# ScalarE forms inverse roots by logarithm and exponential, and GpSimd multiplies for two of sixteen scan units

**Profile.** How to read it: one execution, slowest core, us unless ns; L and a number is a source line. 1 busy time by engine, 2 the same in 40 slices (tenths; PEclk the granted TensorE clock), 3 DMA queues, 4 the chain that set the end, 5 groups by cost and what they waited for, 6 DMA issues and landing times.

```text
span 577.4 us, 6481 instructions
## 1 busy us (share of the span) xinstructions
PE 498.6 (86%) x1555; PEld 240.2 (42%) x1555; DVE 546.2 (95%) x1004; ACT 375.4 (65%) x663; POOL 470.0 (81%) x446
## 2 busy tenths in 40 slices
PE   4889679867887999889997999989997999888892
PEld 3334224323343445354443545354444544344661
DVE  6599999999999999989999999999999999999686
ACT  2977763778458655947677846957676756561573
POOL 6187886798689968799898999899898997978543
PEclk9989999999999999979999999989997999799997
DMA  4251231123212322122221131212222222100001
GB/s 98 56 188 53 99 119 70 42 75 110 74 73 75 105 78 67 43 73 76 74 92 56 59 111 49 84 67 91 74 91 75 64 97 68 65 1 0 20 18 38
DMA packets 27589, 41.43 MB, mean 72 GB/s; under 512 B 5718, under 2 KB 19232, under 8 KB 27552
## 3 DMA queue, kind: packets, MB, share of 16 engines
q1 hardware_dynamic: 26752, 40.75, 21.5%
q10 hardware_dynamic: 800, 0.27, 0.2%
HBM read 38.65 MB, written 2.36 MB: 71 GB/s over the span
## 4 chain that ended last, share of the span: by engine, by line
PE 38%; DVE 20%; issue 17%; ACT 14%; POOL 8%; DMA 1%; DVEq 0%; ACTq 0%; POOLq 0%
PE y_ps L1470 14%; DVE h L1120 11%; PE w_ps L1337 7%; ACT decay L854 5%; DVE bu_ps L1112 4%; POOL prod L654 3%; PE w_ps L1402 2%; PE w_ps L1423 2%; PE w_ps L1451 2%; PE b_ps L1461 2%; POOL hm L641 2%; PE y_ps L1395 1%; DVE st L1026 1%; ACT L854 1%; PE w_ps L1379 1%
## 5 line engine op out<-in xcount | busy, mean ns | idle before, releaser
L654 POOL TENSOR_TENSOR prod<-h,csb 128x1024 f32<-128x1024 f32 x128 | 301.6, 2358 | 45.0 <-issue 29.3
L1470 PE MATMUL y_ps<-prod,ident 128*128 128x512 f32 x512 | 248.4, 611 | 2.1 <-DVE yg L1057 1.1
L854 ACT ACTIVATE decay<-dt,nega 128x512 f32<-128x512 f32 x256 | 168.1, 715 | 9.1 <-DVE h L1120 8.8
L1470 PEld LDWEIGHTS y_ps<-prod,ident 128*128 128x128 f32 x512 | 100.6, 197 | 90.2 <-issue 82.5
L1112 DVE TENSOR_TENSOR bu_ps<-b_ps,dx 128x512 f32<-128x512 f32 x128 | 86.5, 676 | 2.7 <-PE b_ps L1461 2.1
L1112 DVE TENSOR_TENSOR b_ps<-b_ps,dx 128x512 f32<-128x512 f32 x128 | 88.0, 688 | 0.3 <-POOL dx L598 0.3
L1120 DVE TENSOR_TENSOR_SCAN h<-decay,carry,bu_ps 128x512 f32<-128x512 f32 x64 | 81.3, 1271 | 0.0
L1120 DVE TENSOR_TENSOR_SCAN h<-decay,carry,b_ps 128x512 f32<-128x512 f32 x64 | 80.3, 1254 | 0.0
L1120 DVE TENSOR_TENSOR_SCAN h<-decay,bu_ps 128x512 f32<-128x512 f32 x64 | 77.4, 1210 | 0.1
L1461 PE MATMUL b_ps<-S,sel 99*128 99x512 bf16 x126 | 50.1, 398 | 30.6 <-DVE h L1120 29.0
L1120 DVE TENSOR_TENSOR_SCAN h<-decay,b_ps 128x512 f32<-128x512 f32 x64 | 76.4, 1194 | 0.0
(11 more groups left out here) (222 smaller groups left out, 672.2 us busy)
## 6 DMA issues: line engine op xcount, KB each, us to landing
csb<-c_rows SPq DMA_DIRECT2D x64, 512.0 KB, 3.6
xa<-in_L_attn_x_dram SPq DMA_DIRECT2D x8, 256.0 KB, 5.0
xres<-in_L_attn_x_dram SPq DMA_DIRECT2D x8, 256.0 KB, 4.7
out_dram<-ob SPq DMA_DIRECT2D x6, 256.0 KB, 2.5
out_dram<-ob SPq DMA_DIRECT2D x4, 128.0 KB, 1.8
win_n<-in_L_attn_W_in_dram ACTq DMA_DIRECT2D x1, 256.0 KB, 4.2
c_rows<-coef SPq DMA_DIRECT2D x8, 32.0 KB, 1.6
w<-in_L_ffn_W_dram SPq DMA_DIRECT2D x3, 48.0 KB
```

Source lines behind the costliest of these rows:

```text
L654: last = nc.gpsimd.tensor_tensor(prod[:, u % RING, :, :], h[:, u % RING, :, :], cbc, ALU.mult)
L854: nc.scalar.activation(decay[:, place, i, :], dt[:, par, i, :], ACT.Exp, scale=nega[:, i, u:u + 1]).then_inc(s["decay_ready"], 1)
L1470: last = nc.tensor.matmul(y_ps[i][:, :], ident[:, :], prod[:, u % RING, i, :], start=(u == 0), stop=(u == NS - 1))
```

**Starting point.**

| | before |
|---|---|
| median of 3 runs | 582.58 us (579.87 to 582.81) |
| the profiled execution's own time | 579.15 us |
| its span | 577.4 us |
| DVE busy | 546.2 us (95%) |
| PE busy | 498.6 us (86%) |
| POOL busy | 470.0 us (81%) |
| ACT busy | 375.4 us (65%) |
| mean granted clock of PE | 0.965 of full |

**Task.**

```python
def ssm(x, ...):                       # after a layernorm
    xn = x * rsqrt(mean(x * x) + EPS) * g
    x_s, z = split(xn @ W_in.T)
    xc = silu(conv(x_s) + conv_b)
    B_coef, C_coef, log_dt = split(xc @ W_x.T)
    dt = softplus(log_dt @ W_dt.T + b_dt)
    A_bar = exp(dt[..., None] * -exp(A_log))
    Bu = dt[..., None] * B_coef[:, :, None, :] * xc[..., None]
    # for each time step: h = A_bar * h + Bu ; y = einsum('bds,bs->bd', h, C_coef)
    return x + ((y + xc * D) * silu(z)) @ W_out.T

def ffn(x, ...):                       # after a layernorm
    xm = mix(x, mix_kernel)            # three neighbouring tokens
    stacked = einsum(einsum(xm, W1) + b1, W2) + b2      # nine paths
    idx = argmax(tanh(xm @ Wo1 + bo1) @ Wo2 + bo2)
    return layernorm(x + stacked[idx]) * gamma + beta

x = x + layernorm(ssm(layernorm(x)))
x = x + layernorm(ffn(layernorm(x)))
```

**Modification.** The inverse roots of the five norms in the chunks' pieces move from POOL's power operation to ACT: a Ln with the epsilon as bias, an Exp with scale -0.5, a Copy with scale -1 for the negated mean, and four one-column Copies for the product of both. ACT's function tables are now loaded by explicit instructions at the pieces that change them. For the units numbered 6 and 11 (counted from 0) PE no longer spreads B and DVE no longer multiplies: SyncE stores the two rows of B to DRAM and loads each back broadcast over 128 partitions into SBUF, POOL multiplies it by dx into the place of h, and DVE scans in place. The decays of these units go to the two PSUM banks that would have held the products, and ACT forms them one unit later in its order, behind the decay of the following unit. The inverse roots of the tail (half chunks) stay as they are. The diff, cut to its core (the other hunks declare buffers and semaphores, restate the order for the head and the last chunk, and add waits on the new store); of its three cuts from PLAN the first is of ACT, the second of POOL, the third of SyncE:

```diff
+PUS = (6, 11)
+MAIN = "natural_log_exp_and_others"
+TANH = "exp_and_others"
+SILU = "silu_and_others"
+SOFTPLUS = "softplus_and_others"
+ROOTS = "roots"
 
...
+        b_one = sb("b_one", [128, T])
+        b_row = nc.dram_tensor("b_row", (2, len(PUS), T), F32, kind="Internal").ap()
...
         PER = dict(a_rstd=3, a_zx=2 * HALVES, a_zxc=HALVES, a_zs=HALVES, a_dt=HALVES, a_dx=HALVES,
-                   b_ready=NS, bu_ready=NS * HALVES, decay_ready=NS * HALVES,
+                   pool_bu=len(PUS), b_ready=NS - len(PUS), bu_ready=(NS - len(PUS)) * HALVES, decay_ready=NS * HALVES,
                    scanned=NS * HALVES, prod_ready=NS, y_added=NS,
...
                 eng.wait_ge(s[name], value)
 
+
+        def spread_before(u):
+
+            return u - sum(v < u for v in PUS)
+
+        def wait_b(eng, n, u):
+
+            eng.wait_ge(s["b_ready"], n * (NS - len(PUS)) + spread_before(u) + 1)
+
+        def wait_bu(eng, n, u, k):
+
+            eng.wait_ge(s["bu_ready"], (n * (NS - len(PUS)) + spread_before(u)) * HALVES + k)
+
+        def wait_decay(eng, n, u, k):
+
+            turn = u + 1 if u in PUS else u - 1 if u - 1 in PUS else u
+            eng.wait_ge(s["decay_ready"], (n * NS + turn) * HALVES + k)
 
...
@@ -234,18 +260,18 @@
                 ["w1_1"],
                 ["w1_2", "c1_xs"],
                 ["zx0"],
-                ["c2_ohT", "c2_n4"],
-                [],
-                ["zx1", "mask_0", "a_norm"],
+                ["c2_ohT", "c2_grs", "c2_n4"],
+                [],
+                ["zx1", "mask_0", "a_rstd", "a_norm"],
                 ["silu_x", "silu_z"],
-                ["mask_1", "c1_n"],
+                ["mask_1", "c1_rs", "c1_n"],
                 ["mask_2", "coef", "hi"],
                 ["a_xT"],
                 ["mid"],
-                ["c1_xf"],
+                ["c1_xrs", "c1_xf"],
                 ["c1_xfT", "dt_act"],
                 ["c2_xm"],
-                ["c2_n3"],
+                ["c2_rs", "c2_n3"],
...
@@ -268,18 +294,18 @@
             ],
             "pool": [
                 [],
-                ["c2_grs"],
-                [],
-                ["a_rstd"],
+                [],
+                [],
+                ["pool_bu0"],
                 ["c2_out"],
-                ["c1_rs", "hm_0"],
+                ["hm_0"],
                 [],
                 ["c1_x1", "hm_1"],
                 ["rem1", "hm_2"],
-                ["c1_xrs"],
+                ["pool_bu1"],
                 ["S"],
                 [],
-                ["c2_rs"],
+                [],
                 ["dx"],
...
@@ -287,11 +313,11 @@
             "sync": [
                 [],
                 ["c_load3"],
-                [],
+                ["b_load0"],
                 ["c_load4"],
                 ["c2_out"],
                 ["c_load5"],
-                [],
+                ["b_load1"],
                 ["c_load6"],
                 ["c_store"],
...
+                    sp_.dma_start(b_row[par, k:k + 1], coef[u:u + 1, :]).then_inc(s["b_stored"], 16)
+
+            def b_load(k):
+                def piece_(n, par):
+                    sp_.wait_ge(s["b_stored"], 16 * len(PUS) * (n + 1))
+                    wait(sp_, "pool_bu", n, k)
+                    sp_.dma_start(b_one[:, :], b_row[par, k:k + 1].broadcast_to([128, T])).then_inc(s["b_loaded"], 16)
+                return piece_
 
             def c_load(k):
                 def piece_(n, par):
...
             pool.wait_ge(s["vec_const"], 1)
 
-            def a_rstd(n, par):
-
-                wait(pool, "a_mv", n)
-                wait(pool, "a_xr", n - 1)
-                if n == 1:
-                    pool.wait_ge(s["first_xr"], 1)
-                wait(pool, "c1_xs", n - 4)
-                nc.gpsimd.tensor_scalar(nm[:, 0, :], mv[:, 0, :, 0], -1.0, None, ALU.mult)
-                nc.gpsimd.tensor_scalar(vv[:, 0, :], mv[:, 0, :, 1], 1.0 + EPS_RMS, EPS_LN * EPS_RMS, ALU.mult, ALU.add)
-                nc.gpsimd.tensor_scalar(vv[:, 1, :], mv[:, 0, :, 1], EPS_LN, None, ALU.add).then_inc(s["a_rstd"], 1)
-                wait(pool, "a_rstd", n, 1)
-                nc.gpsimd.tensor_tensor(roots[:, n % 4], vv[:, :, :], mhalf[:, :, :], ALU.pow).then_inc(s["a_rstd"], 1)
-                wait(pool, "a_rstd", n, 2)
-                nc.gpsimd.tensor_tensor(nb[:, 0, :], nm[:, 0, :], roots[:, n % 4, 0, :], ALU.mult).then_inc(s["a_rstd"], 1)
-
...
                 wait(pool, "b_ready", n - 2)
                 nc.gpsimd.tensor_tensor(S[:, par, :], rem1[:, :], mib[:, :], ALU.subtract).then_inc(s["a_S"], 1)
+
+            def pool_bu(k):
+                u = PUS[k]
+
+                def piece_(n, par):
+                    pool.wait_ge(s["b_loaded"], 16 * (len(PUS) * n + k + 1))
+                    wait(pool, "a_dx", n)
+                    wait_unit(pool, "prod_ready", n, u - RING)
+                    nc.gpsimd.tensor_tensor(h[:, u % RING, :, :], dx[:, par, :, :],
+                                            b_one[:, :].unsqueeze(1).broadcast_to([128, HALVES, T]), ALU.mult)\
+                        .then_inc(s["pool_bu"], 1)
+                return piece_
 
             def dx_(n, par):
                 wait(pool, "a_silu", n, 1)
...
             act.dma_start(cw[:, :, :], conv_w.rearrange("(h p) k -> p h k", p=128)).then_inc(s["win_loaded"], 16)
+            loaded = [""]
+
+            def tables(name):
+
+                serves = {MAIN: (MAIN, TANH), TANH: (TANH,), SILU: (SILU,), SOFTPLUS: (SOFTPLUS,), ROOTS: (MAIN,)}[name]
+                if loaded[0] not in serves:
+                    nc.scalar.preload_act_table_set(serves[0])
+                    loaded[0] = serves[0]
+
+            tables(ROOTS)
             act.wait_ge(s["front_loaded"], 16 * N_FRONT)
             nc.scalar.activation(aexp[:, :, :], alog[:, :, :], ACT.Exp).then_inc(s["aexp_ready"], 1)
+            act.wait_ge(s["vec_const"], 1)
+
+            def root(sem_mv, sem_rs, sem_used, i):
+                def piece_(n, par):
+                    dst = roots[:, n % 4, 0, :] if i == 0 else rs[:, i, :]
+                    wait(act, sem_mv, n)
+                    wait(act, sem_rs, n - 1)
+                    wait(act, sem_used, n - 1)
+                    if i == 0:
+                        if n == 1:
+                            act.wait_ge(s["first_xr"], 1)
+                        wait(act, "c1_xs", n - 4)
+                    tables(ROOTS)
+                    nc.scalar.activation(lv[:, i, :], mv[:, i, :, 1], ACT.Ln, bias=eps[:, 0:1])
+                    if i == 0:
+                        nc.scalar.activation(lv[:, NORMS, :], mv[:, i, :, 1], ACT.Ln, bias=eps[:, 1:2],
+                                                    scale=1.0 + EPS_RMS)
+                    nc.scalar.activation(nm[:, i, :], mv[:, i, :, 0], ACT.Copy, scale=-1.0).then_inc(s[sem_rs], 1)
+                    wait(act, sem_rs, n, 1)
+                    if i == 0:
+                        nc.scalar.activation(roots[:, n % 4, 1, :], lv[:, NORMS, :], ACT.Exp, scale=-0.5)
+                    nc.scalar.activation(dst, lv[:, i, :], ACT.Exp, scale=-0.5)\
+                        .then_inc(s[sem_rs], 1)
+                    wait(act, sem_rs, n, 2)
+                    for t in range(NT):
+                        last = nc.scalar.activation(nb[:, i, t:t + 1], nm[:, i, t:t + 1], ACT.Copy, scale=dst[:, t:t + 1])
+                    last.then_inc(s[sem_rs], 1)
+                return piece_
 
             def winT_copy(k):
                 act.wait_ge(s["wT_done"], k + 1)
...
@@ -760,10 +832,12 @@
                 return piece_
 
             def silu_x(n, par):
+                tables(SILU)
                 wait(act, "a_zxc", n)
                 nc.scalar.activation(xc[:, par], xc[:, par], ACT.Silu).then_inc(s["a_silu"], 1)
...
@@ -843,23 +919,35 @@
                 return piece_
 
             def decays(n, par, u):
+                tables(MAIN)
 
                 place = u % RING
-                wait_unit(act, "scanned", n, u - RING, HALVES)
+                if u not in PUS:
+                    wait_unit(act, "scanned", n, u - RING, HALVES)
                 if n == 0 and u == 0:
                     act.wait_ge(s["vec_const"], 2)
                 for i in range(HALVES):
                     if u == 0:
                         wait(act, "a_dt", n, i + 1)
-                    nc.scalar.activation(decay[:, place, i, :], dt[:, par, i, :], ACT.Exp,
-                                         scale=nega[:, i, u:u + 1]).then_inc(s["decay_ready"], 1)
+                    if u in PUS:
+                        wait_unit(act, "scanned", n, u - (B_BANKS, 1)[i], HALVES, (HALVES, 1)[i])
+                        dst = (b_ps[u % B_BANKS], bu_ps)[i][:, :]
+                    else:
+                        dst = decay[:, place, i, :]
+                    nc.scalar.activation(dst, dt[:, par, i, :], ACT.Exp, scale=nega[:, i, u:u + 1])\
+                        .then_inc(s["decay_ready"], 1)
 
```

(67 more changed lines are left out.)

**Effect.** New time over old: 1.0696, so slower.

The changed kernel takes 620.62 us (median of 4 runs, 620.31 to 625.58), the kernel before 581.25 us in the same comparison: a ratio of 1.0696 (95% interval 1.0632 to 1.0761), about 40 us slower. It was forecast at 568 us. The span grew by 46.5 us, from 577.4 to 623.9; that is more than the 40 us because the profiled execution of the changed kernel, at 625.58 us, was the longest of its four, and that of the kernel before, at 579.15 us, a short one.

What follows compares the result with a forecast made beforehand. VectorE and TensorE were taken to bind together in the middle steps. Three first steps gain 8 us and five fuller ones 7 us, 15 us of 582.6, so 568 us; range 558 to 581 us.

Steps and rivals of the forecast that it cites:

- ScalarE has 19 us of 65 to spare: Middle steps: ScalarE has about 19 us of 65 to spare, spent waiting for TensorE; its load goes from 46 to near 56.
- The size of the roots: On ScalarE, per step: five roots of seven to nine tiny operations, some 0.2 us each, about 8 us.
- The table loads: On ScalarE, per step: the moved roots add two table loads of 1.28 us each.
- GpSimd doesn't become the limit: GpSimd gains two products and gives the roots away, about 1.0 us for each power alone, so it doesn't limit.
- The gain of 2.73 us per step: VectorE drops two multiplies of 0.68 us in each of two units: 2.73 us per step, 21.8 us in eight steps.
- The low end of the range, 558 us: The fast end of the forecast range, 558 us, said to be the full VectorE gain.
- The 1.5 us per step that TensorE was said to leave room for: In the five fuller steps TensorE, hardly relieved, leaves room for a gain of about 1.5 us each, 7 us.
- The strongest way to the other side: ScalarE brings decays or evacuations late after roots and loads; eight steps lose 3.6 us each beside the 2.73 gained: 590 us.

**Why the prediction was wrong.**

**Main cause.** The inverse roots of the norms (up to five per chunk, 31 in all) were moved onto ScalarE, which had no time to spare where they were put. With the roots and their table loads on ScalarE and no product moved, the kernel took 610.86 us (1.0560 times the time before), 31 us more, where the whole change lost 40 us (620.62 us). With the roots back on GpSimd and the products moved it took 595.06 us, 15 us more than before; so the roots make some 26 to 31 us of the 40, depending on which half is taken away first. The larger part of the roots' cost are the small operations themselves: without the added table loads the kernel took 1.0310 times the time before (596.48 us), with the 21 added loads alone 1.0107 times (585.53 us), and with both 1.0560 times.

**How it gets to the end.** Each engine works in order. ScalarE had no gap for 11.8 us between the evacuation of the convolution and the norm n in one step of the trace before, and needed 15.2 us for it after, by two roots of 1.8 and 1.5 us. Over the whole changed kernel GpSimd stood 32.0 us for that norm (10.3 before), and VectorE's statistics 13.6 us for GpSimd's sum, a wait that the kernel before doesn't have. With the roots alone on ScalarE, VectorE stood 61.8 us in all (31.2 before), of them 12.5 us for that sum and 12.5 us for the rows of B that TensorE spreads (2.1 before).

The changed kernel's wait of GpSimd and that of TensorE behind the same chain of ScalarE:

```profile
POOL x L652 <- ACT n L779: 32.0, 6, 8.8
...
PE w_ps L1530 <- ACT zs L844: 9.7, 3, 4.2
```

**The step "ScalarE has 19 us of 65 to spare" failed.** The forecast of its load was right: 46 to near 56 us per step, and the trace shows 56.25 and 56.33 in stretches of 70 us. What failed was to take the mean idle time as slack. The prediction did see that the first root stands ahead of the silu, but charged for it only by a gain of 1.5 in place of 2.7 us in five steps, some 6 us in all; the roots alone cost 31 us. The idle time lay ahead of ScalarE's waits for TensorE, while the stretch behind such a wait, which others wait for, had none. That it is this place in ScalarE's order that costs, and not ScalarE's greater load as such, is read from the trace; no run put the roots at another place of its order.

**The size of the roots** was put at about 8 us per step. The groups of the changed kernel:

```profile
L742 ACT ACTIVATE lv<-mv,eps 128x4 f32<-128x4 f32 x31 | 8.9, 288 | 0.1
L754 ACT ACTIVATE nb<-nm,rs 128x1 f32<-128x1 f32 x92 | 19.6, 283 | 0.7
L746 ACT ACTIVATE nm<-mv 128x4 f32<-128x4 f32 x31 | 5.9, 191 | 0.0
L750 ACT ACTIVATE rs<-lv 128x4 f32<-128x4 f32 x23 | 4.7, 205 | 0.7
```

With the four smaller groups (6.8, 2.3, 1.6 and 1.5 us) that is 51.3 us, 6.4 per chunk, half of it the one-column copies that multiply the mean by the root. As neighbours overlap, ScalarE's busy time rose by less: by 45.3 us (375.4 to 420.7) with these operations and no added loads. So this term was of the right size. An operation on one column takes hardly less than one on four: 283 beside 288 ns with a scale or bias read from a tile; with constants four columns take 189 to 205 ns. The Trainium skill, "ScalarE: Activation LUTs", section "What ACT_TABLE_LOAD costs", states 186 ns plus 0.833 ns an element, and some 93 ns for each operand read from a tile; by that four columns take 189 ns with constants and 282 ns with one such operand, and the trace agrees.

**The table loads** were put at two more per step. The trace has 55 loads against 34, 2.6 per step, each 1283 ns. Eight of the 55 are doubled: the explicit load of the softplus set is followed by a second one at the softplus itself. The 21 added loads cost 6 us by themselves. The same section states 1283 ns for a load, which the trace has, and some 1380 ns of drain with it, which it doesn't show here: in the changed kernel the load at 319.51 us begins 0.02 us behind the end of the exponentials and the silu begins 0.02 us behind its end.

**The step "GpSimd doesn't become the limit" failed.** Its load indeed fell (470.0 to 447.8 us), but the place of its second product was not looked at. It stands behind a sum that waits for ScalarE, two masked products, the remainder and two of the products of h by C, and the scan waited 33.4 us for it in seven steps. With the roots back on GpSimd, so that ScalarE was as before, this wait was still 31.4 us and the kernel took 595.06 us (1.0262). With the product moved ahead of the sum as well it took 587.84 us (1.0138), still 8 us more than before: GpSimd was busy 506.5 us there, and VectorE stood 12.9 us for its sum and 10.3 us for rows of B, most of these behind a wait of TensorE for GpSimd's masked product. So with the roots left to it and two products more, GpSimd was what VectorE waited for. In the whole change the move of the product alone brought 620.62 us down to 605.77 us.

**The gain of 2.73 us per step** was over-sized. It counted 0.68 us for each multiply, but they overlap at their ends. From the start of a unit's first multiply to the start of its first scan:

```profile
277.17 0.68 DVE L1206 TENSOR_TENSOR bu_ps<-b_ps,dx 128x512 f32<-128x512 f32 x1
...
278.34 1.27 DVE L1219 TENSOR_TENSOR_SCAN h<-decay,carry,bu_ps 128x512 f32<-128x512 f32 x1
```

That is 1.17 us a unit, 2.3 per step and 19 us in all. VectorE's work fell by 15.8 us in the changed kernel and by 17.4 and 17.0 us with the products alone, at the late and at the early place. The low end of the range, 558 us, was called the full gain, but even 21.8 us taken from 582.6 us leave 560.8. None of the gain showed in the time: even in the best of the runs with products on GpSimd VectorE stood 25 us more than before. The 1.5 us per step that TensorE was said to leave room for was not tested by a run.

**The strongest way to the other side**, in which ScalarE comes late with everything behind a root or a table load, had the right mechanism for the larger half. Its loss of 3.6 us per step was near what the roots alone cost (31 us, 3.9 per step). Its 590 us were still too low, since it took the gain of 2.73 us per step off that loss, which never showed in the time, and left out that one product is late without ScalarE's doing.

**What stays open.** TensorE's busy time rose by 18.3 us (498.6 to 516.9) with sixteen fewer matmuls, and its mean granted clock fell from 0.965 to 0.932. Not all of that is ScalarE's: with the products alone it was 0.951 and 0.945. In windows of 3 us of the changed kernel (us, busy PE, PEld, DVE, ACT, POOL, then clock), with the wait for ScalarE of 2.76 us ahead of 322.49 us:

```profile
320.00:323.00 3.00, 0.51 (x2) 0.31 (x3) 3.00 (x4) 2.97 (x5) 2.49 (x2) 1.00 0.04 14
323.00:326.00 3.00, 3.00 (x6) 1.14 (x6) 2.58 (x4) 2.99 (x5) 0.00 (x0) 0.60 0.01 3
```

A mean of 0.60 is mostly the lower of the clock's two levels (1.2 GHz); in the two windows behind it the clock was 0.83 and 1.00. In the kernel before the wait at this place was 0.92 us and the clock stayed at 1.00. Four accumulating matmuls took 3.06 us behind the long wait and 1.88 us ahead of it. So at this place the late ScalarE was paid for twice. How many of the 40 us this makes was not separated by a run. The Trainium skill, "TensorE: Matmul & The Clock Gate", section "What's actually happening", says that throttled is the state by default and that activity releases it, which agrees with these rows.

The other open point is a cost of the products on ScalarE's side. It writes the decays of the two units into PSUM banks that VectorE's scans have to free first, and stood 18.0 us for that in the changed kernel, 31.1 and 37.7 us with the products alone; the kernel before has no such wait. No run left only this out.

**What to carry to other kernels.**

An engine's free time in a window is no slack; look at the stretch between one of its waits and the result that others wait for, and add the new work to the length of that stretch. In a kernel where all engines work in order, work moved to an engine must be priced by what stands in front of it and behind it in that engine's order: the second product took GpSimd only 2.36 us and cost VectorE up to 6.1 us of waiting each time. Tiny operations are bought by the piece: four one-column copies took 0.85 us where GpSimd's one multiply of four columns took 0.20.

**What the runs showed that was not expected.**

The scan with its decay in PSUM and its input and output in the same place in SBUF costs the same as with other places (1197 and 1208 ns beside 1194 to 1210 without a carry). In a row of work without a gap, a table switch on ScalarE cost 1283 ns and nothing more. Loading tables by hand did not stop the automatic load of the softplus table, which came once more behind each explicit one (8 times 1283 ns).
